# First layer of a five-layer kernel: q, k and v for two tiles at once, second norm folded into the residual, and another order on TensorE

### Which function is being tuned?

```python
h = _bn(x, bn1_gamma, bn1_beta, bn1_mean, bn1_var)
win = h.reshape(B, C, Hn, WS, Wn, WS).transpose(0, 2, 4, 3, 5, 1).reshape(-1, ws2, C)
qk = win @ qk_w.T + qk_b
v = win @ v_w.T + v_b
q, k = jnp.split(qk, 2, axis=-1)
q, k, v = (to_heads(q), to_heads(k), to_heads(v))
attn = jnp.einsum('whqd,whkd->whqk', q, k) * SCALE
attn = jax.nn.softmax(attn + bias.transpose(2, 0, 1)[None], axis=-1)
out = jnp.einsum('whqk,whkd->whqd', attn, v)
...
out = out @ proj_w.T + proj_b
return _bn(x + out, bn2_gamma, bn2_beta, bn2_mean, bn2_var)
```

### Which lines change?

q and k of two tiles are made by one matmul each (256 columns), v of two tiles by eight matmuls in a row. q and k are evicted for two tiles at once (one operation for q and four for k), and v by two operations for each pair; GpSimd copies the input of two tiles at once. On TensorE, q and k no longer follow the scores: in even steps q and k of the next pair, in odd steps its v, stand at the end of the step, behind the projection. The second norm is split: ScalarE scales and shifts the residual once, in four large operations at the start of the layer, and VectorE adds the projection times the scale to it. The projection writes its columns in the order of the image. The copy of the attention's output ahead of the projection moves from VectorE to ScalarE.

```diff
@@
         bias0 = take([P, 1024])
         h0 = take([P, L0_GROUP, P])
         hall = tt[:, :, :]
-        km0 = take([P, 2, 2, 4, 64])
-        q0 = take([P, 2, P])
+        km0 = take([P, 2, 2, 2, 4, 64])
+        q0 = take([P, 2, 2 * P])
         vp0 = take([P, L0_GROUP, 2, 4, 96])
@@
         sm0 = take([P, 2, 2, 16])
         pT0 = take([P, 8, P])
         oT0 = take([P, P])
-        xs0 = take([P, P])
         l0 = {n: sem("l0_" + n) for n in (
             "h", "hu", "qk", "q", "km", "vp", "v", "sc", "biased", "mx", "shift", "exp", "sum", "rc", "norm", "pT", "pTs",
             "pv", "oTs", "proj", "xs", "x0")}
@@
             eng.drain().then_inc(stage_done, 1)
             eng.wait_ge(stage_done, 4 * s)
-        def by_window(ap):
-            return ap.rearrange("c (y w x) -> c w y x", y=WS, w=2)
         @block.sync
         def _(sp):
             xv = a["x"].rearrange("b c n -> c b n")
@@
             def l0_h(i, s):
-                pool.tensor_copy(h0[:, s, :], hall[:, bass.ds(i, 1), :].rearrange("c o q -> c (o q)")).then_inc(l0["hu"], 1)
+                pool.tensor_copy(h0[:, s:s + 2, :], hall[:, bass.ds(i, 2), :]).then_inc(l0["hu"], 1)
             def l0_step(cur, prev):
                 if cur is not None:
                     k, s = cur
                     i, u = L0_GROUP * k + s, s % 2
-                    if not isinstance(i, int) or i + 2 < 2 * B:
-                        if not first(i, 2):
-                            pool.wait_ge(l0["vp"], i - 1)
+                    if s % 2 == 1 and (not isinstance(i, int) or i + 3 < 2 * B):
+                        pool.wait_ge(l0["vp"], 2 * k + s // 2 + 1)
                         if not first(i, L0_GROUP):
                             pool.wait_ge(l0["h"], 8)
-                        l0_h(i + 2, (s + 2) % L0_GROUP)
+                        l0_h(i + 3, (s + 3) % L0_GROUP)
                     pool.wait_ge(l0["mx"], i + 1)
                     x = ss0[:, s, :].rearrange("p (b k) -> p b k", k=64)
                     pool.tensor_tensor(x, x, mx0[:, u, :].unsqueeze(2).broadcast_to([P, 16, 64]),
@@
             pool.wait_ge(l0["h"], 2)
             l0_h(0, 0)
-            l0_h(1, 1)
+            l0_h(2, 2)
             staged(pool, 2 * B // L0_GROUP, L0_GROUP, 1, l0_step)
             stage_end(pool, 1)
@@
             act.wait_ge(setup, 10)
             act.wait_ge(setup_pool, 1)
-            def l0_qk(i, u):
-                act.wait_ge(l0["qk"], i + 1)
-                if not first(i, 2):
-                    act.wait_ge(l0["sc"], i - 1)
-                act.activation(q0[:, u, :], ps[:, 0, 0:P], ACT.Identity, bias=vec("bq0")).then_inc(l0["q"], 1)
-                for v in range(4):
-                    ins = act.activation(km0[:, u, :, v, :], ps[:, 0, P:2 * P].rearrange("c (w k) -> c w k", w=2), ACT.Identity,
-                                         bias=kb0[:, v:v + 1], scale=cst("mask0")[:, v:v + 1])
-                ins.then_inc(l0["km"], 1)
+            def l0_q(j, u):
+                act.wait_ge(l0["qk"], j + 1)
+                if not first(j, 2):
+                    act.wait_ge(l0["sc"], 2 * j - 2)
+                act.activation(q0[:, u, :], ps[:, 0, 0:2 * P], ACT.Identity, bias=vec("bq0")).then_inc(l0["q"], 1)
+            def l0_km(u, v):
+                act.activation(km0[:, u, :, :, v, :], ps[:, 0, 2 * P:4 * P].rearrange("c (t w k) -> c t w k", t=2, w=2),
+                               ACT.Identity, bias=kb0[:, v:v + 1], scale=cst("mask0")[:, v:v + 1]).then_inc(l0["km"], 1)
+            def l0_v(j, s):
+                act.wait_ge(l0["vp"], j + 1)
+                bank = 5 if first(j, 1) else 0
+                for h in range(2):
+                    r = slice(64 * h, 64 * h + 64)
+                    src = ps[r, bank, :].rearrange("p (x h d) -> p x h d", h=2, d=D0)[:, :, h, :]
+                    dst = vp0[r, s:s + 2, :, :, :].rearrange("p s w a (t x) -> p (s w a t) x", x=48)[:, :, D0 * h:D0 * h + D0]
+                    ins = act.activation(dst, src, ACT.Copy)
+                ins.then_inc(l0["v"], 1)
+            def l0_residual(q):
+                act.wait_ge(l0["h"], 2 * q + 2)
+                x = big0[:, q * 1024:(q + 1) * 1024]
+                act.activation(x, x, ACT.Identity, bias=c2, scale=s2).then_inc(l0["x0"], 1)
             def l0_step(cur, prev, prev2, prev3):
                 if prev is not None:
@@
                     act.activation(ss0[:, s, :], ss0[:, s, :], ACT.Exp).then_inc(l0["exp"], 1)
                 if cur is not None:
                     k, s = cur
-                    i = L0_GROUP * k + s
-                    if not isinstance(i, int) or i + 1 < 2 * B:
-                        l0_qk(i + 1, (s + 1) % 2)
+                    i, j = L0_GROUP * k + s, 2 * k + s // 2
+                    more = not isinstance(i, int) or i + 2 < 2 * B
+                    if s % 2 == 0:
+                        if not first(i, L0_GROUP):
+                            act.wait_ge(l0["pv"], i - 2)
+                        l0_v(j, s)
+                    elif more:
+                        for v in range(1, 4):
+                            l0_km((s // 2 + 1) % 2, v)
+                if prev3 is not None:
+                    i3 = L0_GROUP * prev3[0] + prev3[1]
+                    act.wait_ge(l0["pv"], i3 + 1)
+                    act.wait_ge(l0["proj"], i3)
+                    act.activation(oT0[:, :], ps[:, 7, 0:P], ACT.Copy).then_inc(l0["oTs"], 1)
                 if prev2 is not None:
                     i2 = L0_GROUP * prev2[0] + prev2[1]
                     if prev3 is not None:
@@
                         act.activation(pT0[:, 4 * a2:4 * a2 + 4, :].rearrange("p b q -> p (b q)"), ps[:, 5 + a2, :],
                                        ACT.Copy).then_inc(l0["pTs"], 1)
                 if cur is not None:
-                    act.wait_ge(l0["vp"], i + 1)
-                    if not first(i, L0_GROUP):
-                        act.wait_ge(l0["pv"], i + 1 - L0_GROUP)
-                    for h in range(2):
-                        r = slice(64 * h, 64 * h + 64)
-                        src = ps[r, 0, 2 * P:4 * P].rearrange("p (x h d) -> p x h d", h=2, d=D0)[:, :, h, :]
-                        dst = vp0[r, s, :, :, :].rearrange("p w a (t x) -> p (w a t) x", x=48)[:, :, D0 * h:D0 * h + D0]
-                        ins = act.activation(dst, src, ACT.Copy)
-                    ins.then_inc(l0["v"], 1)
-                if prev3 is not None:
-                    i3 = L0_GROUP * prev3[0] + prev3[1]
-                    act.wait_ge(l0["xs"], i3 + 1)
-                    act.activation(big1[:, bass.ds(i3 * P, P)], xs0[:, :], ACT.Identity, bias=c2,
-                                   scale=s2).then_inc(l0["x0"], 1)
-            l0_qk(0, 0)
+                    if s % 2 == 0 and more:
+                        l0_q(j + 1, (s // 2 + 1) % 2)
+                        l0_km((s // 2 + 1) % 2, 0)
+                    if first(i, 4):
+                        l0_residual(i)
+            l0_q(0, 0)
+            for v in range(4):
+                l0_km(0, v)
             staged(act, 2 * B // L0_GROUP, L0_GROUP, 3, l0_step)
             stage_end(act, 1)
@@
                         dve.wait_ge(l0["pT"], 8 * (i + 1 - L0_GROUP))
                     dve.tensor_tensor(ss0[:, s, :].rearrange("p (g k) -> p g k", g=4), ps[:, 1:5, 0:HW],
                                       bias0[:, :].rearrange("p (g k) -> p g k", g=4), ALU.add).then_inc(l0["biased"], 1)
-                if prev3 is not None:
-                    i3 = L0_GROUP * prev3[0] + prev3[1]
-                    dve.wait_ge(l0["pv"], i3 + 1)
-                    dve.wait_ge(l0["proj"], i3)
-                    dve.tensor_copy(oT0[:, :], ps[:, 7, 0:P]).then_inc(l0["oTs"], 1)
                 if cur is not None:
                     dve.wait_ge(l0["biased"], i + 1)
                     if not first(i, 2):
@@
                         dve.wait_ge(l0["norm"], i1 - 1)
                     dve.reciprocal(sm0[:, u1, 1, :], sm0[:, u1, 0, :]).then_inc(l0["rc"], 1)
                 if prev3 is not None:
+                    i3 = L0_GROUP * prev3[0] + prev3[1]
                     dve.wait_ge(l0["proj"], i3 + 1)
-                    dve.wait_ge(l0["x0"], i3)
-                    dve.tensor_tensor(by_window(xs0[:, :]), ps[:, 7, P:2 * P].rearrange("c (w y x) -> c w y x", w=2, y=WS),
-                                      by_window(big0[:, bass.ds(i3 * P, P)]), ALU.add).then_inc(l0["xs"], 1)
+                    dve.wait_ge(l0["x0"], 1 if first(i3, 1) else 4)
+                    dve.scalar_tensor_tensor(big1[:, bass.ds(i3 * P, P)], ps[:, 7, P:2 * P], s2, big0[:, bass.ds(i3 * P, P)],
+                                             ALU.mult, ALU.add).then_inc(l0["xs"], 1)
                     if prev3[1] % 2 == 0 and not first(i3, 2):
+                        dve.wait_ge(l0["xs"], i3)
                         image_stats(L0_GROUP // 2 * prev3[0] + prev3[1] // 2 - 1)
```

(57 more changed lines are left out.)

### Where does the old version spend its time?

How to read it: one execution, slowest core, us unless ns; L and a number is a source line. 1 busy time by engine, 2 the same in 40 slices (tenths; PEclk the granted TensorE clock), 3 DMA queues, 4 the chain that set the end, 5 groups by cost and what they waited for, 6 DMA issues and landing times. The chain is left out here.

```text
span 1120.5 us, 22738 instructions
## 1 busy us (share of the span) xinstructions
PE 838.9 (75%) x7256; PEld 644.4 (58%) x7256; DVE 742.0 (66%) x1717; ACT 620.1 (55%) x1934; POOL 550.5 (49%) x594
## 2 busy tenths in 40 slices
PE   4777775996699999997102766189999999999316
PEld 2555554775466666665101545078878888887213
DVE  6999993676477777776782000256977887786675
ACT  4899994775487777785100222156656665655000
POOL 5788882465322222222003788466666766765101
PEclk9999998999699999999555887589999999999558
DMA  8700000000000000000501333700000000000202
GB/s 267 187 6 0 0 2 1 1 0 1 1 2 1 1 0 0 0 1 2 150 3 41 57 56 43 163 2 2 2 1 0 0 0 0 1 2 1 75 1 80
DMA packets 44275, 32.24 MB, mean 29 GB/s; under 512 B 2902, under 2 KB 41078, under 8 KB 44214
## 3 DMA queue, kind: packets, MB, share of 16 engines
q1 hardware_dynamic: 38311, 27.00, 8.4%
q0 software_dynamic: 5808, 4.46, 3.0%
q10 hardware_dynamic: 96, 0.03, 0.0%
HBM read 18.56 MB, written 12.86 MB: 28 GB/s over the span
## 5 line engine op out<-in xcount | busy, mean ns | idle before, releaser
L1021 ACT ACTIVATE arena<-ps,arena 128x256 f32<-128x256 f32 x256 | 117.8, 472 | 36.3 <-DVE arena L1550 23.4
L2074 PEld LDWEIGHTS ps<-arena 128*128 128x128 f32 x1024 | 121.8, 192 | 15.6 <-issue 12.4
L2074 PE MATMUL ps<-arena 128*128 128x128 f32 x1024 | 127.9, 278 | 1.4 <-POOL arena L704 1.4
L2052 PE MATMUL ps<-arena,wdn 128*128 128x256 f32 x512 | 123.0, 384 | 2.2 <-POOL wdn L681 2.2
L935 ACT ACTIVATE arena<-ps,arena 128x256 f32<-128x256 f32 x256 | 118.3, 486 | 4.0 <-DVE arena L1322 3.5
L704 POOL TENSOR_TENSOR arena<-wpost,arena 128x512 f32<-128x512 f32 x64 | 66.5, 1039 | 93.0 <-DVE arena L1555 93.0
L2052 PEld LDWEIGHTS ps<-arena,wdn 128*128 128x128 f32 x512 | 94.7, 192 | 13.8 <-POOL wdn L681 2.7
L1550 DVE TENSOR_REDUCE arena<-ps 128x4 f32<-128x1024 f32 x64 | 77.9, 1218 | 31.0 <-PE ps L2052 30.8
L1322 DVE TENSOR_REDUCE arena<-ps 128x4 f32<-128x1024 f32 x64 | 78.1, 1222 | 15.7 <-PE ps L1900 15.4
L537 POOL TENSOR_TENSOR arena<-arena 128x1024 f32<-128x1024 f32 x32 | 61.1, 1909 | 35.1 <-DVE arena L1104 35.0
L1900 PE MATMUL ps<-arena 32*128 32x256 f32 x512 | 72.3, 408 | 3.2 <-ACT arena L935 2.3
(11 more groups left out here) (322 smaller groups left out, 2170.2 us busy)
## 6 DMA issues: line engine op xcount, KB each, us to landing
rows_d<-big SPq DMA_DIRECT2D x2, 2048.0 KB, 8.7
big<-sums_d SPq DMA_DIRECT2D x4, 768.0 KB, 8.9
big<-in_x SPq DMA_DIRECT2D x4, 512.0 KB, 8.4
sums_d<-wdn SPq DMA_DIRECT2D x1, 2048.0 KB, 10.6
sums_d<-tt SPq DMA_DIRECT2D x1, 2048.0 KB, 15.5
out<-wdn SPq DMA_DIRECT2D x8, 256.0 KB, 2.1
arena<-in_wup SPq DMA_DIRECT2D x8, 170.5 KB, 2.5
wdn<-in_wdn SPq DMA_DIRECT2D x1, 1360.0 KB
```

Source lines behind the costliest of these rows:

```text
L1021: act.activation(p3[:, u, h, :], ps[:, 2 * u + h // 2, (h % 2) * HW:(h % 2 + 1) * HW], ACT.Exp, bias=mx3[:, u, h:h + 1], accum_out=sm3[:, ...
L2052: ins = pe.matmul(ps[:, 2 * u + t // 2, (t % 2) * HW:(t % 2 + 1) * HW], qx3[:, bu, 4 * c4 + t, :, :].rearrange("p h q -> p (h q)"), qk3[:, ...
L2074: pe.matmul(ps[:, 4 + kt, t * P:(t + 1) * P], p3[:, pc % 2, t, kt * P:kt * P + P], mix3[:, pc % 2, t, :], start=True, stop=True).then_inc( ...
```

### How fast was the old version?

| | |
|---|---|
| time, median of 3 runs | 1129.77 us (1129.5 to 1130.79) |
| the profiled execution's own time | 1122.3 us |
| span of its trace | 1120.5 us |
| TensorE busy | 838.9 us (75%) |
| VectorE busy | 742.0 us (66%) |
| ScalarE busy | 620.1 us (55%) |
| GpSimd busy | 550.5 us (49%) |
| mean granted TensorE clock | 0.892 |

### Did it help?

Run time went up by 0.52%.

| | before | after |
|---|---|---|
| time, median of 12 runs each | 1129.26 us (1124.96 to 1132.12) | 1134.46 us (1130.15 to 1139.48) |
| ratio | | 1.0052, 95% interval 1.0038 to 1.0067 |
| the profiled execution's own time | 1122.3 us | 1135.79 us |
| span of its trace | 1120.5 us | 1134.0 us |

What follows compares the result with a forecast made beforehand. A ring of waits through four engines bounds the first layer: 9.47 - 0.28 + 0.59 = 9.78 us per lap passing v, so fourteen laps lose 0.3 us each, about 4 us, giving 1133 us, range 1123 to 1138 us.

Steps and rivals of the forecast that it cites:

- a longer ring through v: First layer's ring of waits: laps passing v grow from 9.47 to 9.78 us; fourteen lose 0.3 us each, about 4 us.
- v on the ring: TensorE, odd steps: v of two tiles stands where v of one took 0.59 us until the scores, plus 0.59 us.
- The copy leaving VectorE: VectorE, between bias and maximum: without the copy there, a lap gains about 0.28 us.
- q and k as free: TensorE before the change: q and k stand ahead of its 0.81 us wait for GpSimd, so they cost nothing.
- q and k in their new place: TensorE, even steps: q and k replace v, 0.8 us for 0.59, at about 0.42 us per 256-column matmul.
- the laps that pass v: First layer: at 9.78 us these are slower than the others, about 9.4 us, and set the pace.
- the laps that pass q and k: First layer, the other interleaved laps: about 9.4 us each, not setting the pace.
- Start and end: First layer's pipeline: filling perhaps 1 us longer for the larger first pair, drain as much shorter without ScalarE's last norm.
- ScalarE's savings: ScalarE, first layer: savings from the norm and from fewer, larger evictions are off the ring; no size given.
- The other side that was named: VectorE's own work sets the pace, about 4.3 us per tile; 27 tiles gain 0.4 us each, about 1119 us; faster: 0.25.

### Why was the prediction right, and where its steps were off?

**What was forecast and what came.** Forecast were 1133 us and a slower kernel by about 4 us; measured were 1134.46 us after 1129.26 us, 0.52% slower (0.38 to 0.67%). The direction and the main mechanism, a longer ring through v, were right. The lap was forecast to grow by 0.31 us and grew by 0.19 us at full clock, q and k were wrongly counted as free in the kernel before, and the clock was left out. These errors partly cancelled, so that 1133 us lies so near is in part luck.

**The main cause.** The layer's pace is set by a ring of waits: bias and maximum on VectorE, subtraction and multiplication on GpSimd, then transposes, projection, v and scores on TensorE, then the next bias. The change put v of two tiles behind the projection, inside this ring, in every second step, and q and k in the other steps. q and k had stood before ahead of a wait of TensorE for GpSimd (0.81 us in one step), where they cost little. From v to the scores the ring now takes 1.03 us where it took 0.59. Over eleven laps of two tiles each, at full clock, the part from the transposes to the scores grew by 0.43 us, the part from bias to maximum shrank by 0.17 and the one from scores to bias by 0.07, so that a lap takes 9.65 us where it took 9.46. With half of v left out, and six filler matmuls per lap in TensorE's waits with and without it, the mean lap fell from 9.63 to 9.45 us: the second tile's v on the ring is the reason. It is its place and not the work as such, since the filler, about 1.6 us of matmuls per lap in the waits, left the laps at 9.6 to 9.7 us. With this filler, which kept TensorE's clock up in every lap from the fifth tile on, the changed kernel was still 0.32% slower than before (0.15 to 0.50%), 1132.44 us. In the traces the layer ended 2.9 us later: 0.7 us until the fifth tile and 2.3 us over the next 27.

**The step that was missing: TensorE's clock.** The prediction took the full clock of the trace of before for granted. In the changed kernel's trace five of thirteen laps (of two tiles each) were granted 0.85 of full speed and lasted 11.0 to 11.3 us, together 7.8 us longer than laps at full clock. The transposes took 1.73 us instead of 1.09 and v 1.86 instead of 1.09, mostly at the 1.2 GHz level instead of 2.4 (granted clock 0.55 over that stretch). What TensorE did just before was to wait 0.92 and 1.24 us with 0.65 us of work between; a lap at full clock had waits of 0.89 and 1.36 us in the same places. Six short filler matmuls per lap in these waits brought every lap from the fifth tile on to the full clock, and the layer's end 7.7 us forward. The Trainium skill (TensorE: Matmul & The Clock Gate, part 1, "What's actually happening") puts it so: "the default state is throttled, and activity releases the throttle". The filler run agrees with it, with a clock of 1.00 in all its laps from there on after 0.85 in five of thirteen. On the medians the filler is worth 2.0 us (1134.46 to 1132.44), but the intervals of the two ratios overlap, so how much the low clock costs on average is not settled. Nor is what makes it fall: in the kernel before, with q and k left out altogether, TensorE was busy for 6.5 us of a lap of 9.4, less than the 7.2 of 9.6 in the changed kernel, and only one lap had a low clock.

**v on the ring: right in kind, too large.** Forecast were 0.59 us more for the second tile's v, by the time of the first. Measured were 0.44 us more (1.03 instead of 0.59): eight matmuls in a row, busy 1.09 us, cost less than twice four, busy 0.66 us.

**The copy leaving VectorE, and q and k as free: both wrong.** The prediction credited 0.28 us per lap to the copy between bias and maximum going to ScalarE, and counted q and k as free in the kernel before, as they stand ahead of a wait of TensorE. The maximum did start sooner, 1.30 us after the bias instead of 1.47 on average over the eleven laps (1.26 instead of 1.54 in the lap first read). But with the copy put back on VectorE in the changed kernel it started at 1.34 us, and laps at full clock lasted 9.70 us instead of 9.6 to 9.7. In the kernel before with q and k left out and the copy in place it started at 1.34 us too, and the lap fell from 9.46 to 9.32 us. So about 0.04 us of the 0.17 belong to the copy. The rest came from q and k, which cost the old lap 0.14 us: they held up the product with v, for which the copy waited.

**q and k in their new place: slightly too small.** Forecast were 0.8 us for two matmuls of 256 columns until the scores; measured were 0.96 us (92.35 to 93.31 us in the trace). The 0.42 us that the forecast took for one matmul is the mean of one record, and such a matmul shows as two that overlap. It changed nothing, because the laps that pass v set the pace, as forecast. With half of v left out the laps that pass q and k set it, at 9.46 us, where the forecast had them at about 9.4: with no more v on the ring than before, the change would have won nothing in the lap (9.46 us before).

**Start and end.** Forecast were about 1 us lost in the filling of the pipeline and as much won in the drain. The fifth tile's bias came 0.66 us later (38.05 after 37.39 us); from the last bias to the group norm it took 14.30 us after 14.52, a gain of 0.2 us. The transposes of two of the last tiles took 1.97 us there instead of 1.09, so what the drain gains at full clock is not shown.

**ScalarE and the norm.** That ScalarE's savings would be off the ring held: it was busy 598.7 us instead of 620.1, and the time rose. The other side that was named, that the lighter VectorE and ScalarE would let VectorE set the pace at 1119 us, did not come: VectorE waited 0.97 us for the scores at the end of a lap at full clock, the one from 90.45 to 100.07 us.

### What carries over to other kernels?

Where engines hand work around in a ring, look first at where each engine waits: work that stands in a wait costs little, and moving work behind the operation that ends the wait puts it on the ring, however much is saved elsewhere. Look also for what queues behind the work in the wait: here a copy on another engine did. Fewer and larger operations on an engine off the ring bought nothing here, and batching two tiles on an engine in the ring can lengthen the lap that has to pass the batch. When such a change also takes work out of TensorE's waits, read the granted clock lap by lap in the new trace, since the old trace's durations may not hold: here the same transposes took 1.09 us in some laps and 1.73 in others.

### What was not expected of the hardware?

An f32 matmul of 128 columns, each with a weight load, took 0.26 us in a row of such matmuls and shows as two records. Cutting q and k of the kernel before from 128 to 8 columns left 0.36 us for a matmul, after 0.39 to 0.46, and 0.51 us from the start of q to the next product on TensorE, after 0.62. So matmuls made sixteen times narrower saved only 0.11 us of the two here. The granted clock of TensorE fell to 0.85 in five of thirteen laps of a steady loop, every second or third one, while the laps between them, with the same instructions, kept the full clock.
